# An attention and quantized feed-forward layer on eight cores: the weight product moved ahead of the values at the start

**Profile.** One profiled execution on the slowest core, in us unless ns is written; L12 is line 12 of the kernel. 1 busy time (PEld: TensorE's weight loads), 2 busy tenths in 40 slices (PEclk: granted clock), 3 DMA queues, 4 the chain that ended last, 5 costly groups with the idle time before them and its releaser, 6 DMA issues.

```text
span 339.4 us, 5469 instructions; the slowest of 8 cores (336.5 to 339.4 us)
## 1 busy us (share of the span) xinstructions
PE 326.3 (96%) x1702; PEld 160.5 (47%) x1734; DVE 190.5 (56%) x359; ACT 124.2 (37%) x232; POOL 79.6 (23%) x46
## 2 busy tenths in 40 slices
PE   6699999999999999999999999999999999999994
PEld 6544554444444444444454444444445454444442
DVE  1766750392002443422355478787887878868884
ACT  1344542254331000220365243444443435525670
POOL 0005100000001000000202055343454434452572
PEclk9799999999999999999999999999999999999999
DMA  6999999996204400090223156873777555786326
GB/s 153 317 323 328 166 163 163 245 229 106 111 2 128 119 2 1 9 183 0 50 77 95 34 117 166 155 167 116 143 174 199 132 152 105 166 191 131 87 100 211
DMA packets 51068, 46.82 MB, mean 138 GB/s; under 512 B 40160, under 2 KB 40416, under 8 KB 51040
## 3 DMA queue, kind: packets, MB, share of 16 engines
q1 hardware_dynamic: 47824, 40.18, 47.6%
q0 software_dynamic: 3216, 6.29, 10.0%
HBM read 31.52 MB, written 8.39 MB: 118 GB/s over the span
## 4 chain that ended last, share of the span: by engine, by line
PE 89%; issue 3%; ACT 2%; DVE 2%; DMA 2%; DVEq 0%; ACTq 0%
PE psF L410 25%; PE psF L517 17%; PE psF L533 16%; PE psBF L553 13%; PE psBF L500 8%; PE psF L444 4%; PE psF L424 3%; DMA x0i<-x 2%; PE psBF L394 1%; DVE st L618 1%; ACT xqf L892 1%; PE psF L432 1%; PE psF L566 1%; ACT xq L896 0%; ACT xn L927 0%
## 5 line engine op out<-in xcount | busy, mean ns | idle before, releaser
L356 POOL TENSOR_TENSOR x1b<-x,bb_sb 128x1024 f32<-128x1024 f32 x15 | 35.3, 2352 | 137.2 <-DVE x L714 137.2
L517 PE MATMUL psF<-xnT,QT 128*128 128x512 bf16 (+3 forms) x316 | 61.2, 347 | 0.2
L533 PE MATMUL psF<-Vt,AT_sb 128*128 128x512 bf16 x263 | 60.0, 379 | 0.5
L553 PE MATMUL psBF<-wqt_sb,xqT 128*128 128x512 bf16 x207 | 47.3, 379 | 0.3 <-DVE xqT L818 0.3
L517 PEld LDWEIGHTS psF<-xnT,QT 128*128 128x128 bf16 x320 | 30.3, 98 | 30.5 <-issue 0.2
L410 PE MATMUL psF<-wv_sb,xnT 128*128 128x512 bf16 x187 | 42.3, 379 | 0.3
L906 ACT ACTIVATE A_sb<-psF,st 128x1024 bf16<-128x1024 f32 (+7 forms) x24 | 20.6, 859 | 56.5 <-DVE st L683 51.3
L533 PEld LDWEIGHTS psF<-Vt,AT_sb 128*128 128x128 bf16 x272 | 26.0, 98 | 29.5 <-issue 0.3
L672 DVE CAST QT<-psF 128x512 bf16<-128x512 f32 x16 | 11.1, 692 | 42.4 <-PE psF L410 42.4
L714 DVE SCALAR_TENSOR_TENSOR x<-psF,st,xr 128x512 f32<-128x512 f32 x32 | 23.3, 747 | 16.3 <-PE psF L533 16.2
L363 POOL TENSOR_TENSOR outf<-t,x1b 128x1024 f32<-128x1024 f32 x12 | 28.2, 2351 | 16.1 <-DVE t L744 16.1
(11 more groups left out here) (79 smaller groups left out, 306.8 us busy)
## 6 DMA issues: line engine op xcount, KB each, us to landing
xr<-x SPq DMA_DIRECT2D x16, 512.0 KB, 4.7
y<-outf SPq DMA_DIRECT2D x14, 512.0 KB, 3.3
xbuf<-x SPq DMA_DIRECT2D x13, 512.0 KB, 11.3
wkT_sb<-wv SPq DMA_DIRECT2D x4, 512.0 KB, 11.4
Wm<-wv SPq DMA_DIRECT2D x4, 512.0 KB, 16.6
wqT_sb<-wqT POOLq DMA_DIRECT2D x4, 512.0 KB, 17.2
wkT_sb<-wkT POOLq DMA_DIRECT2D x4, 512.0 KB, 19.6
wqt_sb<-wqt POOLq DMA_DIRECT2D x1, 2048.0 KB, 9.4
```

The costliest lines, as they stand in the source:

```text
L356: g.tensor_add(x1b_of(h)[:], x1[h % 2][:], bb[:]).then_inc(sem["s_x1b"], 1)
L517: ins = te.matmul(psS[k][:, b:b + n], QT[:, kc * S + ti * 128: kc * S + (ti + 1) * 128], xnT[:, c0:c0 + n], start=(kc == 0), stop=(kc == K ...
L533: ins = te.matmul(psMM[:, sl * 512:(sl + 1) * 512], AT_sb[h % 2][:, jj, :], Vt[:, jj * D + sl * 512: jj * D + (sl + 1) * 512], start=(jj = ...
L553: ins = te.matmul(psFFN(j, HALVES[sl]), xqT_of(j)[:, kc, :], wqt[:, kc * D + sl * 512: kc * D + (sl + 1) * 512], start=(kc == 0), stop=(kc ...
```

**Old kernel.**

| what | value |
|---|---|
| measured time, median of 3 | 341.15 us |
| profiled execution, its own time | 340.95 us |
| span of the slowest core in it (core 2) | 339.4 us |
| spans of the eight cores | 336.5 to 339.4 us |
| TensorE busy (matmul) | 326.3 us, 96% |
| VectorE busy | 190.5 us, 56% |
| ScalarE busy | 124.2 us, 37% |
| share of TensorE in the chain that ended last | 89% |
| DMA, whole span | 46.82 MB, mean 138 GB/s |

**Task.**

```
def _L0_attn_ref(x, Wk, Wq, Wv):
    K = x @ Wk
    Q = x @ Wq
    V = x @ Wv
    scores = jnp.einsum('bnd,bmd->bnm', Q, K) / jnp.sqrt(jnp.float32(d))
    scores = jnp.where(causal[None, :, :], scores, -jnp.inf)
    attn = jax.nn.softmax(scores, axis=-1)
    return attn @ V
...
    # the feed-forward: rows quantized to int8
    amax = jnp.max(jnp.abs(x2d), axis=-1, keepdims=True)
    x_scale = jnp.maximum(amax, EPS) / 127.0
    x_q = jnp.clip(jnp.round(x2d / x_scale), -128, 127).astype(jnp.int8)
    acc = jax.lax.dot_general(x_q, weight_q, ...)
    out = acc.astype(jnp.float32) * x_scale * weight_scale[None, :] + bias
...
    x = x + _L0_attn_ref(_layernorm(x), Wk, Wq, Wv)
    x = x + _L0_ffn_ref(_layernorm(x), weight_q, weight_scale, bias)
```

**Patch.** The order of the first stage becomes: Wm (16 groups), the queries of block 0 (8), the values of tiles 0 to 13, the queries of block 3 (8), the values of tiles 14 and 15, and then the attention stage as before. Wq^T and the left half of Wk^T are packed side by side into `wl` (eight chunks of 128 x 1536 fp32), the right half of Wk^T into `wr` (four pieces). SyncE loads these first and the rows of tiles 0 to 3 behind them. ScalarE casts the Wq part of a chunk and VectorE the Wk part. The first eight groups of Wm run side by side in all eight PSUM banks, one contraction chunk at a time; the next six likewise, by the pieces of `wr`; the last two between the transposes of tiles 0 to 3. Wv comes on the GpSimd queue, cast in the transfer, once row tile 1 has landed and all weights are cast. TensorE transposes tiles 0 to 3 only; 4 to 15 are transposed by DMA. The dummy matmuls are 70 at the start and none later (before: 75 and 51). The fp32 staging lies in the buffers of the values, the transposed rows and Wv.

```diff
+    def psG(g):
+        b = g if g in (6, 7) else (g + 2) % 6 if g < 6 else g % 6
+        if b >= 6:
+            return psBF[:].bitcast(F32)[:, (b - 6) * 512:(b - 5) * 512]
+        return (psF1, psF2, psF3)[b // 2][:, (b % 2) * 512:(b % 2 + 1) * 512]
 
 
...
 
-    groups = [("v", t, sl) for sl in range(2) for t in range(NT0)]
-    groups += [("v", t, sl) for t in range(NT0, NTD) for sl in range(2)]
-
-    groups += [("m", ac, sl) for sl in range(2) for ac in range(KC)]
-    groups += [("v", t, sl) for t in range(NTD, NT) for sl in range(2)]
-
-    groups += [("q", c, b4) for b4 in (3, 0, 2, 1) for c in range(KC)]
+
+    groups = [("m", ac, sl) for sl in range(2) for ac in range(KC)]
+    groups += [("q", c, 0) for c in range(KC)]
+
+    groups += [("v", t, sl) for t in range(NT - 2) for sl in range(2)]
+    groups += [("q", c, 3) for c in range(KC)]
+    groups += [("v", t, sl) for t in range(NT - 2, NT) for sl in range(2)]
+
+    groups += [("q", c, b4) for b4 in (2, 1) for c in range(KC)]
+
+
+
+    by_act = [groups[g][0] == "v" or g < KC and g % 2 == 0 or KC <= g < NM for g in range(NG)]
+
+    def values(t):
+        return NMQ + 2 * t + (KC if t >= NT - 2 else 0)
+
+
+    def nev(g):
+        return sum(a == by_act[g] for a in by_act[:g + 1])
 
...
 
-            def load_wv(p):
-
-                sy.dma_start(wvf[p], wv_h[p * 128:(p + 1) * 128, :]).then_inc(
-                    sem[f"d_wv{p}"], 16)
-
-
+
+            for p in range(8):
+                sy.dma_start(wlf[p], wl_h[p * 128:(p + 1) * 128, :]).then_inc(
+                    sem[f"d_wl{p}"], 16)
+            for p in range(4):
+                sy.dma_start(wrf[p], wr_h[p * 128:(p + 1) * 128, :]).then_inc(
+                    sem[f"d_wr{p}"], 16)
             sy.dma_start(x0i[:], x0_h).then_inc(sem["d_x0"], 16)
-            load_rows(1)
-            load_wv(0)
-            load_rows(2)
-            load_wv(1)
-            load_rows(3)
-            for p in range(2, 6):
-                load_wv(p)
-            load_rows(4)
-            load_wv(6)
-            load_wv(7)
-            for t in range(5, NTD):
+            for t in range(1, NT0):
                 load_rows(t)
 
-            sy.wait_ge(sem["d_wq3"], 16)
-            for t in range(NTD, NT):
-                load_rows(t)
-            for t in range(NTD, NT):
+            sy.wait_ge(sem["d_wv5"], 16)
+            load_rows(NT0)
+            load_rows(NT0 + 1)
+            for t in range(NT0, NT):
+                if t + 2 < NT:
+                    load_rows(t + 2)
                 sy.wait_ge(sem["s_xn"], t + 1)
                 sy.dma_start_transpose(
                     xnT[:].rearrange("p (c s) -> p c s", s=S)[:, :, t * 128:(t + 1) * 128],
                     xnbuf[t % 3][:]).then_inc(sem[f"d_xT{t % 3}"], 16)
-
-            sy.wait_ge(sem["d_wk3"], 16)
             sy.dma_start(wsb[:], wsb_h).then_inc(sem["d_wsb"], 16)
             sy.dma_start(bb[:], bb_h).then_inc(sem["d_bb"], 16)
...
         def gpsimd_program(g):
-            def load_pair(w_sb, w_dram, p, name):
-
-                g.dma_start(
-                    w_sb[:, 2 * p * D:(2 * p + 2) * D].rearrange("p (c d) -> p c d", d=D),
-                    w_dram[p * 256:(p + 1) * 256, :].rearrange("(c p) d -> p c d", p=128)
-                ).then_inc(sem[name], 16)
-
-
-            wait_x(g, NT0 + 1)
-
-            g.wait_ge(sem["s_wv"], 4)
-            for p in range(4):
-                load_pair(wqTs, wqT_h, p, f"d_wq{p}")
-                load_pair(wkTs, wkT_h, p, f"d_wk{p}")
-            g.wait_ge(sem["s_grp"], NV + NM)
+
+            wait_x(g, 1)
+            g.wait_ge(sem["s_wk"], 12)
+            for p in range(8):
+                g.dma_start(wvs[:, p * D:(p + 1) * D],
+                            wv_h[p * 128:(p + 1) * 128, :]).then_inc(sem[f"d_wv{p}"], 16)
+            g.wait_ge(sem["s_grp"], NG)
             g.dma_start(wqt[:].rearrange("p (c d) -> p c d", d=D),
                         wqt_h.rearrange("(c p) d -> p c d", p=128)).then_inc(sem["d_wqt"], 16)
             g.wait_ge(sem["d_bb"], 16)
...
-                wait(te, "s_xnT0", min(t - 1, NTA))
-                wait(te, "s_xnT", t - 1 - NTA)
+                if t < 2:
+                    wait_copied(te, 6 + t)
+                else:
+                    te.wait_ge(sem["s_xnTa"], t - 1)
...
-            def bank_free(g):
-
-                if g >= NQB:
-                    if g - NQB < NV + NM:
-                        te.wait_ge(sem["s_evV"], g - NQB + 1)
-                    else:
-                        te.wait_ge(sem["s_evW"], g - NQB - NV - NM + 1)
+            def chunks(g, kcs):
+                for kc in kcs:
+                    lhsT, rhs = grp_ops(*groups[g], kc)
+                    ins = te.matmul(psG(g), lhsT, rhs, start=(kc == 0), stop=(kc == KC - 1))
+                if kcs[-1] == KC - 1:
+                    ins.then_inc(sem["s_grp"], 1)
 
             def group(g):
-                bank_free(g)
-                for kc in range(KC):
-                    lhsT, rhs = grp_ops(*groups[g], kc)
-                    ins = te.matmul(psQ(g % NQB), lhsT, rhs, start=(kc == 0),
-                                    stop=(kc == KC - 1))
-                ins.then_inc(sem["s_grp"], 1)
-
-            def first_values(sl, q, tiles):
-
-                te.wait_ge(sem["s_wv"], sl * 4 + q + 1)
-                for t in tiles:
-                    te.wait_ge(sem["s_xnT0"], t + 1)
-                    g = sl * NT0 + t
-                    if q == 0:
-                        bank_free(g)
-                    for kc in (2 * q, 2 * q + 1):
-                        lhsT, rhs = grp_ops("v", t, sl, kc)
-                        ins = te.matmul(psQ(g % NQB), lhsT, rhs, start=(kc == 0),
-                                        stop=(kc == KC - 1))
-                    if q == 3:
-                        ins.then_inc(sem["s_grp"], 1)
             te.wait_ge(sem["s_zero"], 1)
-            idle_turns(75)
+            idle_turns(70)
+
+            for kc in range(KC):
+                te.wait_ge(sem["s_wq"], kc + 1)
+                te.wait_ge(sem["s_wk"], kc + 1)
+                for g in range(KC):
+                    chunks(g, (kc,))
+
+            for kcs in ((0, 1), (2, 3), (4, 5, 6, 7)):
+                te.wait_ge(sem["s_wk"], KC + kcs[-1] // 2 + 1)
+                for g in range(KC, KC + NQB):
+                    if kcs[0] == 0:
+                        wait_copied(te, g - KC)
+                    chunks(g, kcs)
             transposes(0)
-            idle_turns(16)
-            first_values(0, 0, (0,))
-            idle_turns(4)
+            group(NM - 2)
             transposes(1)
-            idle_turns(16)
-            first_values(0, 0, (1,))
-            first_values(0, 1, (0, 1))
+            group(NM - 1)
             transposes(2)
-            idle_turns(15)
-            first_values(0, 0, (2,))
-            first_values(0, 1, (2,))
-            first_values(0, 2, (0, 1, 2))
             transposes(3)
-            first_values(0, 3, (0, 1, 2))
-            for q in range(4):
-                first_values(0, q, (3,))
-            for q in range(3):
-                first_values(1, q, (0, 1, 2, 3))
-            transposes(4)
-            first_values(1, 3, (0, 1, 2, 3))
-            for t in range(NT0, NTD):
-                if t < NTA:
-                    te.wait_ge(sem["s_xnT0"], t + 1)
-                else:
-                    te.wait_ge(sem["s_xnT"], t + 1 - NTA)
-                group(2 * t)
-                if t + 1 < NTD:
-                    transposes(t + 1)
-                group(2 * t + 1)
-            six_groups(NV1, ["d_wq", "d_wk"])
-            for g in range(NV1 + NQB, NV1 + NM):
-                group(g)
-            for t in range(NTD, NT):
-                te.wait_ge(sem[f"d_xT{t % 3}"], 16 * n_xT(t))
-                group(NM + 2 * t)
-                group(NM + 2 * t + 1)
-            te.wait_ge(sem["s_evV"], NV1 + NM)
-            for g in range(NV + NM, NV + NM + NQ):
-                group(g)
+            te.wait_ge(sem["s_xnTa"], 3)
+            te.wait_ge(sem["s_xnTd"], 1)
+            for c in range(KC):
+
+                if c in (0, KC // 2):
+                    wait_copied(te, KC - 1 if c == 0 else NM - 1)
+                    wait_copied(te, KC - 2 if c == 0 else NM - 1)
+                group(NM + c)
+            for t in range(NT):
+                if t >= NT0:
+                    te.wait_ge(sem[f"d_xT{t % 3}"], 16 * n_xT(t))
+                for sl in range(2):
+                    if t == 0:
+                        for p in range(4 * sl, 4 * sl + 4):
+                            te.wait_ge(sem[f"d_wv{p}"], 16)
+                    group(values(t) + sl)
+                if t == NT - 3:
+                    for u in (NT - 2, NT - 1):
+                        te.wait_ge(sem[f"d_xT{u % 3}"], 16 * n_xT(u))
+                    for c in range(KC):
+                        group(NQ3 + c)
...
@@ -506,7 +482,8 @@
```

(240 more changed lines are left out.)

**Outcome.**

| | before | after |
|---|---|---|
| profiled execution, its own time | 340.95 us | 356.99 us |
| spans of the eight cores | 336.5 to 339.4 us | 350.1 to 355.2 us |
| TensorE busy (matmul) | 326.3 us, 96% | 326.5 us, 92% |
| first queries start (slowest core) | - | 46.43 us |
| first scores start (slowest core) | 131.68 us | 144.86 us |

First the page of the kernel after: the rows of TensorE over 40 slices of 8.9 us, the chain that ended last by engine, and the group of the scores (what it made, busy time, mean ns of one, idle time before it and what ended that).

A forecast was written before the change was run, and what follows sets the result against it. TensorE, 96% busy, was taken to set the end. Queries at 44 us plus 82.9 us of groups put scores at 127 us, 4.7 us sooner; less half a microsecond for small waits, 337.0 us was predicted, range 335.0 to 340.0.

The forecast's parts named there:

- the first scores at 127 us: End of the first stage: scores start at 127 us, 4.7 us sooner than the 131.68 us of the kernel before.
- The attention stage runs back to back after the first stage.: From first stage to attention: no pause on TensorE, so the gain is how much earlier the first scores start.
- From 44 us, 48 groups remain, 82.9 us, dense if Wv and the DMA transposes are in time.: First stage after the first queries: 48 groups without gaps, 82.9 us, tiles 4 to 15 coming one per 3.45 us.
- First queries at about 44 us.: Early first stage: tiles 2 and 3 land near 40 us, 3.5 us from landing to transposes, queries at about 44 us.
- 330 was allowed: Weight loads at the start: 330 GB/s allowed, so the 8.4 MB of weights are in at about 30 us.
- strongest way to slower: First half of Wm: clock halves between chunks, first queries at about 50 us, kernel 343 us; slower overall given 0.11.
- the forecast's half microsecond for small waits: Allowance for small waits: half a microsecond taken off the 4.7 us by which scores start sooner.
- the 4.7 us: Start of the scores: 4.7 us sooner than in the kernel before, 127 us instead of 131.68.

**Why the prediction was wrong.**

The main cause of the slowdown: the load of the feed-forward weights was asked for only after the last group of the first stage, and TensorE's program waited for it before the first scores, which do not need it. TensorE stood idle for 9.2 to 10.7 us by core and then ran its first 32 score matmuls at a reduced clock: on the slowest core in 8.95 us instead of about 7 (granted 0.63 where it had been 1.00). With that wait alone moved to the first feed-forward product the changed kernel is 2.8 us slower than the kernel before and not 15.8; with that load alone put behind all groups in the kernel before, that kernel goes from 340.44 to 352.16 us.

Point by point, on the slowest core, where the forecast had the first scores at 127 us and they came at 144.86:

- "The attention stage runs back to back after the first stage." This step failed, and cost 9.7 us of idle time plus 2.0 us of slow clock. It was true of the kernel before because there the load was issued at 104.6 us, with two blocks of queries (27.6 us) still to multiply, and landed 9.4 us later, while these queries ran. The change put the values of the last two tiles at the end; the weights go into the buffer of Wv that these values still read, so the load could no longer hide. The diff shows it in one line, the GpSimd wait for `NV + NM` groups that became `NG`; the wait of TensorE stands in lines that the diff does not show, and the forecast has no term for it.
- "From 44 us, 48 groups remain, 82.9 us, dense if Wv and the DMA transposes are in time." The transposes were not: on the slowest core these groups took 88.8 us, 5.9 us more. The forecast let the tiles come at the pace of the values, one per 3.45 us, and had no term for what brings them; but load, statistics, normalization, transfer and the next load formed one loop through SyncE's queue, 8.7 us a turn. A load stands behind the transfer of the tile three earlier, and VectorE takes the next tile's statistics before it normalizes a tile, so a turn moves on by two tiles only: about 4.4 us a tile (the normalizations of tiles 6 and 12 start at 74.42 and 100.59 us). With the rows loaded up to six tiles ahead the groups ran in 83.05 us without a pause, and the kernel was 3.6 us faster than the change as it stands.
- "First queries at about 44 us." They started at 46.43 us here, 45.8 to 49.6 us on the other cores. The weights ran as forecast (305 to 349 GB/s between 10 and 30 us; 330 was allowed). The first row tile was forecast at 32 us; VectorE, which waited for it, began its statistics at 33.5. Left out was the way through ScalarE, whose copies of Wm stand between the tiles' roots and copies: the first tile's statistics were done at 35.1 us and its root was taken at 36.68, behind two such copies. Left out too were the 1.9 us from the start of the last transposes to the first query matmul. So a term of the sum was too small by 2.4 us; its parts are read from the trace, and no run tried them.
- The forecast's strongest way to slower, a clock that falls while TensorE waits between the weight chunks, did appear (0.72 in 10 to 15 us) but on the slowest core did not keep the first half of Wm from ending behind the last chunk: landed at 25.94 us, multiplied by 29.2. On core 3 it did cost time: the clock was 0.50 between 30 and 32 us, and the first queries came at 49.59. On all cores the clock fell in the long wait, which the forecast did not have.

The terms come to 2.4 + 5.9 + 9.7 + 2.0 = 20.0 us, and the measured time lies 19.9 us above the forecast of 337.0. That they meet so closely is partly luck: the forecast's half microsecond for small waits is in none of these terms, and from the first scores to the end the slowest core took 210.3 us instead of 207.7, 0.6 us more than the slow clock explains.

The gain itself was over-estimated. With the wait moved and the rows loaded early together, the kernel takes 0.9992 of the time before (0.9967 to 1.0016). On its slowest core the scores then start 3.1 us sooner than before, on the mean of the cores 2 us; the rest of the 4.7 us is the 1.7 us by which the queries come later than forecast. TensorE then waits 0.4 to 2.1 us for a transposed attention tile near the end, where no core did before. The change as it stands has this wait too, although its scores start later than those of the kernel before; its cause stays open. The interval leaves room for a gain of 1.1 us.

**What to carry to other kernels.**

When a change reorders work, list every transfer whose start condition it rewrites, and look up who waits for it, also where the waiting line is not in the diff: a buffer that is read longer delays whatever is loaded over it. A pipeline's pace can be set by a loop through its queues and buffers, divided by the tiles that one turn moves on, and not by its slowest part; here, with the load two tiles ahead, parts of 1 to 6 us made a turn of 8.7 us for two tiles, 4.4 us a tile.

**What the runs showed of the hardware.**

An idle stretch cost more than its length: behind 9 to 11 us of standstill the first 31 or 32 matmuls of 512 columns in the records took 8.4 to 10.0 us instead of 7.07, on every core of three kernels (the change as it stands, the change with the rows loaded early, and the kernel before with the load put late). And in the trace of the changed kernel the granted clock was 1.00 on all eight cores from 150 to 345 us, where each TensorE was busy for 193 to 194 of the 195 us.
